# Stores of normalised rows and of the last base rows, and the scatters beside them: a change of the order in which they are sent

## The chip, the core and the metric

The kernel runs on one core of a Trainium2 chip. The metric is the time of one execution on the device, in microseconds (us). Its engines are TensorE (PE in the profile; PEld is its weight load), VectorE (DVE), ScalarE (ACT), GpSimd (POOL) and SyncE (SP). Each runs a program of its own, in order; semaphores hold the programs together. DMA transfers are issued by SyncE, ScalarE and GpSimd, and raise a semaphore by 16 when they have landed.

## What is computed

Four batches of 512 rows with 512 columns go through a sparse attention step and a mixture of experts. In short:

```python
xn  = layernorm(x)                                  # first residual branch
A   = sigmoid(sim) where sim >= its 153rd largest in the row, else 0
x1  = x + (1 - g) * xn + g * (A + A.T) / 2          # g = sigmoid(gamma_raw), sim from the context rows
xn2 = layernorm(x1)
logits = xn2 @ router_weight.T + router_bias        # 16 experts, the 4 best of each row
scores = softmax(top 4 of logits), 0 elsewhere
h   = (clip(up) + 1) * gate * sigmoid(1.702 * gate) # gate, up from xn2 @ gate_up_proj[e]
out = x1 + sum over e of scores[e] * (h @ down_proj[e] + down_proj_bias[e])
```

Each of the 2048 rows uses 4 of 16 experts, so there are 8192 pairs of a row and an expert.

## The kernel before

**Two stages.** The first works batch by batch (b = 0 to 3, 4 tiles of 128 rows each): attention, layer norm, router, ranks. The second works through tiles of 128 pairs sorted by expert, four to a lap; the first four (FROZEN) belong to expert 0.

**Three tables in device memory join the stages.** xn_d holds the normalised rows xn2, from which the second stage gathers. acc_d holds the base rows (x1 plus the summed bias of the experts), to which the second stage adds its results. slot_d holds for each slot of an expert's list the row's number and its score.

**What writes them.** SyncE sends xn2 of a batch to xn_d as one store of 1 MB (L327) and the base rows to acc_d as another (L329), in the loop over b. Both leave from one buffer: base_out is xn2. add_bias on VectorE (L1015) overwrites xn2 with the base rows, after a wait on xn2_out for the first store. ScalarE's norm of the next batch overwrites it again, after a wait on acc_out. GpSimd scatters the slots: 16 indirect DMAs of 128 pairs of words a batch (L395), all counted in one semaphore, scat. Batch 0 is scattered after the threshold search of batch 2, batch 1 after that of batch 3, batch 2 after the loop, and batch 3 after the first four gathers. At b = 3 SyncE waits for the first three batches of scatters and loads the slots of the four FROZEN tiles (L324, L325), ahead of the last store of xn2.

**SyncE after the loop.** It waits for the words of the tile table, loads them (L333), waits for all 64 scatters, loads the slots of tiles 4 to 6 (L340), and then loads the weights of the next experts (load_half: L306, L307, L310).

**GpSimd after the loop.** After gathers 0 to 3 (L435) and the scatters of batch 3 it waits for xn2_out and acc_out at 64, that is for all stores. Then come add 0 (L444), gather 4, add 1, gather 5, add 2, and from there one gather of tile T+2 and one add of tile T-1 a tile.

**TensorE in the second stage.** For tile T: half of gate_up, the transposes of tile T-1's hidden rows (tr_h, L831), the transposes of tile T+1's gathered rows (tr_x, L823), the other half of gate_up, and down of tile T-1. All products are at L841.

Of the kernel before, what the change touches and what calls it, by code (L numbers as in the profile page):

```python
# [4 lines left out]
P = 128  # L5
NB, N, H = 4, 512, 512
C = 128
HEADS = 4
E, TOP_K, D = 16, 4, 512
RT = N // P  # L10
NT = NB * RT
TOKENS = NB * N
# [16 lines left out]
EARLY = NB - 1  # L29
# [21 lines left out]
def xattn_moe_kernel(nc, x, ctx_in, wq, wk, gamma_raw, rw, rb, gup, gupb, dwn, dwnb, out):  # L51
# [15 lines left out]
    acc_d = nc.dram_tensor("acc_rows", [TOKENS + P, H], fp32, kind="Internal").ap()  # L67
# [3 lines left out]
    with ctx:  # L71
# [3 lines left out]
        def sem(name):  # L75
            return ctx.enter_context(nc.semaphore(name))
# [31 lines left out]
        payload = sb("payload", [P, NT * TOP_K, 2], u32)  # L108
# [109 lines left out]
        base_out = xn2  # L218
# [12 lines left out]
        S = {}  # L231
        for name in ("const_in", "ctx_in_s", "ctx_rest_in", "pad_out", "pool_c", "dve_c", "zeroed", "bd_in", "bd_high", "bd_split", "dense_high", "dense_split", "wT_ps", "wT_done", "gam_done",
                     "ctxT_ps", "ctxT_done", "q_ps", "k_ps", "qk_done", "s_ps", "s_done", "sig_done",
                     "a_done", "at_ps", "x1_done", "var1", "sd1", "aff1", "base_done", "var2", "sd2", "aff2",
                     "xn2_done", "xn2_out", "xt_ps", "xt_done", "logit_ps", "dl_done", "ex_done", "hot_done",
                     "rank_ps", "dense_done", "scT_ps", "scT_done", "bd_ps", "bo_done", "acc_out", "slots_done",
                     "payload_done", "scat", "chain", "words_done", "cnt_read", "table_in", "table_done", "guess_done", "counted", "moved", "ok_done", "ok_ps",
                     "raw_in0", "raw_in1", "hi_done", "lo_done", "xT_ps", "xh_done", "xl_done", "gu_ps", "gu_read", "gc_done", "sg_done",
                     "h_done", "hT_ps", "hh_done", "hl_done", "y_ps", "y_done", "added",
                     "gated", "fin", "all_added", "achain", "pchain", "turn"):  # L240
            S[name] = sem(name)
        x_in = [sem(f"x_in{b}") for b in range(NB)]
        gslot_in = [sem(f"gslot_in{k}") for k in range(UNROLL)]
        aslot_in = [sem(f"aslot_in{k}") for k in range(UNROLL)]
# [27 lines left out]
        @block.sync  # L272
        def _(sp):
            sp.dma_start(wq_sb[:], wq).then_inc(S["const_in"], 16)
            sp.dma_start(wk_sb[:], wk).then_inc(S["const_in"], 16)
            sp.dma_start(ctx_sb[:, 0:RT, :], ctx_v[:, 0:RT, :]).then_inc(S["ctx_in_s"], 16)
            sp.dma_start(rw_sb[:], rw).then_inc(S["const_in"], 16)
            sp.dma_start(rb_sb[:], rb.rearrange("(a e) -> a e", a=1).broadcast_to([P, E])).then_inc(S["const_in"], 16)
            sp.dma_start(gam[:, 0:1], gamma_raw.rearrange("(a e) -> a e", a=1).broadcast_to([P, 1])).then_inc(S["const_in"], 16)
            sp.dma_start(ctx_sb[:, RT:NT, :], ctx_v[:, RT:NT, :]).then_inc(S["ctx_rest_in"], 16)  # L280
            for b in range(NB):
                sp.dma_start(x_sb[:, b * RT:(b + 1) * RT, :], x_v[:, b * RT:(b + 1) * RT, :]).then_inc(x_in[b], 16)

            sp.wait_ge(S["zeroed"], 2)
            for row in (0, 32, 64):
                sp.dma_start(bd_raw[row:row + E, :], dwnb).then_inc(S["bd_in"], 16)

            sp.wait_ge(S["dve_c"], 3)
            sp.dma_start(slot_d.rearrange("(p a) t -> p a t", p=P), pad_rows.bitcast(u32)).then_inc(S["pad_out"], 16)
            sp.dma_start(xn_d[TOKENS:TOKENS + P, :], zero_rows).then_inc(S["pad_out"], 16)  # L290
            sp.dma_start(acc_d[TOKENS:TOKENS + P, :], zero_rows).then_inc(S["pad_out"], 16)
            sp.dma_start(xn_d[EARLY * N:TOKENS, :].rearrange("(r p) h -> p r h", p=P),
                         zero_rows.unsqueeze(1).broadcast_to([P, RT, H])).then_inc(S["pad_out"], 16)

            def load_half(e, h, bias_at, trio=0, j=0):
                gate_up, down, bias = (gup_v[e], dwn_v[e], gupb[e:e + 1, :]) if isinstance(e, int) else (
                    gup_v[bass.ds(e, 1)].rearrange("a p c d -> p (a c) d"),
                    dwn_v[bass.ds(e, 1)].rearrange("a p c d -> p (a c) d"), gupb[bass.ds(e, 1), :])
                done, at = S[f"raw_in{h}"], RAW[h] * (e if isinstance(e, int) else j)
                for c in range(HALF * h, HALF * (h + 1)):  # L300
                    if c % HALF:
                        if not isinstance(e, int):
                            sp.wait_ge(done, 3 * RAW[h] * trio + at)
                        elif e >= 2:
                            sp.wait_ge(done, at)
                    sp.dma_start(raw_w[:, c, 0:GU], gate_up[:, c, :]).then_inc(done, 16)  # L306
                    sp.dma_start(raw_w[:, c, GU:WIDE], down[:, c, :]).then_inc(done, 16)  # L307
                    at += 32
                    if c == 0:
                        sp.dma_start(bgu[:, bias_at, :], bias.broadcast_to([P, GU])).then_inc(done, 16)  # L310
                        at += 16

            load_half(0, 0, 0)
            load_half(0, 1, 0)
            for b in range(NB):
                rows = slice(b * N, (b + 1) * N)
                if b >= 2:

                    sp.wait_ge(S["lo_done"], HALF * (b - 1))
                    load_half(1, b - 2, 1)  # L320
                if b == EARLY:
                    sp.wait_ge(S["scat"], 16 * RT * TOP_K * EARLY)
                    for k in range(FROZEN):
                        sp.dma_start(gslot[:, k, :], slot_d[k * P:(k + 1) * P, :]).then_inc(gslot_in[k], 16)  # L324
                        sp.dma_start(aslot[:, k, :], slot_d[k * P:(k + 1) * P, :]).then_inc(aslot_in[k], 16)  # L325
                sp.wait_ge(S["xn2_done"], RT * (b + 1))
                sp.dma_start(xn_d[rows, :].rearrange("(r p) h -> p r h", p=P), xn2[:]).then_inc(S["xn2_out"], 16)  # L327
                sp.wait_ge(S["bo_done"], RT * (b + 1))
                sp.dma_start(acc_d[rows, :].rearrange("(r p) h -> p r h", p=P), base_out[:]).then_inc(S["acc_out"], 16)  # L329

            sp.wait_ge(S["words_done"], 1)
            for row in range(2):
                sp.dma_start(tile_tab[0:1, row, :], words[0:TABLE, row:row + 1]).then_inc(S["table_in"], 16)  # L333
            sp.wait_ge(S["table_in"], 32)
            sp.wait_ge(S["scat"], 16 * RT * TOP_K * NB)
            for T in range(1, UNROLL):
                k = (T + 3) % UNROLL
                sp.wait_ge(gathered[k], 16)
                tile = field(sp, word(sp, 1, T), "slots_3")
                sp.dma_start(gslot[:, k, :], slot_d[bass.ds(tile * P, P), :]).then_inc(gslot_in[k], 16)  # L340

            for e in range(2, min(4, E)):
                for h in range(2):
                    sp.wait_ge(S["lo_done"], HC * (e - 1) + HALF * (h + 1))
                    load_half(e, h, e % 3)
            with sp.Fori(1, (E - 1) // 3) as trio:
                for j in range(1, 4):
                    for h in range(2):
                        sp.wait_ge(S["lo_done"], HC * 3 * trio + (HC * (j - 1) + HALF * (h + 1)))
                        load_half(3 * trio + j, h, j % 3, trio, j)  # L350

            sp.wait_ge(S["all_added"], 1)
            sp.dma_start(out_v, acc_d[0:TOKENS, :]).then_inc(S["fin"], 16)
            sp.wait_ge(S["fin"], 16)

        @block.gpsimd
        def _(pool):
# [31 lines left out]
            def scatter(batches, count):  # L389
                for k in range(scattered[0], min(scattered[0] + count, batches * RT * TOP_K)):  # L390
                    if k == 0:
                        pool.wait_ge(S["pad_out"], 64)
                    if k % (RT * TOP_K) == 0:
                        pool.wait_ge(S["payload_done"], k // (RT * TOP_K) + 1)
                    pool.indirect_dma_start(slot_d, bass.IndirectOffsetOnAxis(slot_i[:, k:k + 1], 0),  # L395
                                            payload[:, k, :], None).then_inc(S["scat"], 16)
                    scattered[0] += 1


# [885 lines left out]
```

## Time and profile before

| | us |
|---|---|
| median of 3 runs | 932.94 (932.4 to 933.04) |
| the profiled execution, its own time | 935.29 |
| its span, first to last instruction | 933.4 |
| TensorE busy | 775.2 (83% of the span) |
| VectorE busy | 609.1 (65%) |
| ScalarE busy | 398.8 (43%) |
| GpSimd busy | 340.3 (36%) |
| mean granted TensorE clock | 0.887 of 2.4 GHz |

Rows are in microseconds from the start of the span, and ns where said. A timeline row gives start, duration, engine, line, operation, output<-inputs, count, and in brackets how long the engine was idle before it and what ended that. "us to landing" is from the issue of a DMA to its semaphore. In windows, a figure ahead of (x...) is busy time and that in the brackets a count of instructions.

### The profile page before, as it was taken

The numbers are of one execution on the slowest core, as the hardware profiler recorded it, in microseconds if no ns is written. First come the engines' busy times: TensorE is split into PE (matmuls) and PEld (weight loads), VectorE is DVE, ScalarE is ACT, GpSimd is POOL, SyncE is SP. The second block draws the span as 40 slices with busy tenths as digits, with TensorE's granted clock in tenths as the row PEclk, the third lists the DMA queues.
The fourth block names the chain that finished last, engine by engine and source line by source line (L and its number), as shares of the span: only waits on it lengthen the run. The fifth ranks groups of instructions, "written<-read, shape, count | busy, mean of one in ns | idle before, by whom it ended". The sixth has DMA issues, their size and how long they took to land.

```text
span 933.4 us, 16679 instructions
## 1 busy us (share of the span) xinstructions
PE 775.2 (83%) x3558; PEld 628.2 (67%) x3559; DVE 609.1 (65%) x1068; ACT 398.8 (43%) x659; POOL 340.3 (36%) x383
## 2 busy tenths in 40 slices
PE   4445472536989999999999999999999999999980
PEld 1124252526768888878888887887788878888870
DVE  4686788793756764875757767667766576684540
ACT  3957958513242523443333525433542245242220
POOL 1533475764642423242423323333333232323220
PEclk9656575555999999999999999999999999999995
DMA  8501050715155463665737476567647365633336
GB/s 275 198 0 46 3 74 16 181 44 160 46 138 135 109 164 62 167 169 149 200 74 205 124 171 171 113 196 213 182 107 202 68 179 120 182 65 52 61 57 191
DMA packets 70850, 118.34 MB, mean 127 GB/s; under 512 B 28886, under 2 KB 31190, under 8 KB 70678
## 3 DMA queue, kind: packets, MB, share of 16 engines
q1 hardware_dynamic: 32678, 78.68, 26.0%
q0 software_dynamic: 18336, 38.35, 21.5%
q10 hardware_dynamic: 19728, 0.15, 1.2%
q8 instruction: 34, 0.56, 0.2%
q14 instruction: 74, 0.61, 0.2%
HBM read 87.98 MB, written 33.36 MB: 130 GB/s over the span
## 4 chain that ended last, share of the span: by engine, by line
PE 61%; DMA 4%; POOL 4%; DVE 4%; issue 4%; ACT 2%; ACTq 1%; DVEq 1%; SPq 0%; POOLq 0%
PE gate_up_ps L841 34%; PE bank L841 20%; POOL slot_rows L395 3%; PE bank L823 3%; PE bank L831 3%; DMA xg<-xn_rows,gslot 3%; POOL acc_rows L444 1%; ACT w L654 1%; DMA slot_rows<-payload,slot_i 1%; PE gate_up_ps L738 1%; DMA acc_rows<-yb,aslot 1%; DVE hl L1024 1%; DMA gslot<-slot_rows 1%; DVE w L1061 0%; DVE hot L1151 0%
## 5 line engine op out<-in xcount | busy, mean ns | idle before, releaser
L841 PE MATMUL gate_up_ps<-w,xh 128*128 (+1 forms) x1152 | 363.9, 397 | 0.3 <-DVE xl L1019 0.3
L444 POOL DMA_INDIRECT acc_rows<-yb,aslot x72 | 125.4, 1742 | 422.5 <-ACT yb L636 409.4
L841 PEld LDWEIGHTS gate_up_ps<-w,xh 128*128 128x128 f32 x1152 | 212.5, 190 | 41.2 <-issue 0.5
L841 PE MATMUL gate_up_ps<-w,xl 128*128 (+1 forms) x576 | 226.2, 393 | 0.0
L841 PE MATMUL bank<-w,hh 128*128 (+1 forms) x576 | 180.3, 394 | 7.2 <-DVE hl L1024 6.8
L629 ACT ACTIVATE sg<-gc 128x512 f32<-128x512 f32 x72 | 45.6, 634 | 221.5 <-DVE gc L1034 221.5
L1030 DVE TENSOR_TENSOR gu<-gate_up_ps,bgu 128x1024 f32<-128x1024 f32 x72 | 88.1, 1224 | 70.1 <-PE gate_up_ps L841 69.5
L841 PEld LDWEIGHTS bank<-w,hh 128*128 128x128 f32 x576 | 107.8, 189 | 35.3 <-issue 13.7
L1024 DVE TENSOR_TENSOR hl<-bank,hh 128x512 fp32r<-128x512 f32 x72 | 49.6, 688 | 117.4 <-ACT hh L623 117.4
L841 PEld LDWEIGHTS gate_up_ps<-w,xl 128*128 128x128 f32 x576 | 108.7, 189 | 23.5
L1061 DVE TENSOR_TENSOR w<-raw_w,w 128x1536 f32 x56 | 96.2, 1759 | 26.7 <-issue 18.0
L841 PE MATMUL bank<-w,hl 128*128 (+1 forms) x288 | 112.7, 391 | 0.0
L623 ACT CAST hh<-bank 128x512 fp32r<-128x512 f32 x72 | 42.2, 586 | 160.2 <-PE bank L831 159.1
L435 POOL DMA_INDIRECT xg<-xn_rows,gslot x74 | 88.1, 1191 | 32.7 <-issue 21.3
L654 ACT CAST w<-raw_w 128x1536 f32 x56 | 79.9, 1474 | 6.2 <-issue 5.0
L395 POOL DMA_INDIRECT slot_rows<-payload,slot_i x64 | 65.0, 1016 | 32.0 <-issue 19.0
L526 ACT ACTIVATE junk<-sim,nguess 128x512 bf16<-128x512 f32 x96 | 67.9, 708 | 5.8 <-DVE nguess L958 3.3
L841 PEld LDWEIGHTS bank<-w,hl 128*128 128x128 f32 x288 | 54.4, 189 | 11.2
L636 ACT ACTIVATE yb<-bank,aslot 128x512 f32<-128x512 f32 x72 | 49.6, 689 | 23.6 <-PE bank L841 18.5
L1019 DVE TENSOR_TENSOR xl<-bank,xh 128x512 fp32r<-128x512 f32 x73 | 49.7, 681 | 4.9 <-ACT xh L616 4.9
L1044 DVE TENSOR_TENSOR hb<-h,sg 128x512 f32<-128x512 f32 x72 | 49.9, 693 | 2.7
L823 PE MATMUL bank<-ident,xg 128*128 128x128 f32 x292 | 45.0, 278 | 7.8 <-DMA xg<-xn_rows,gslot 7.7
(201 smaller groups left out, 816.8 us busy)
## 6 DMA issues: line engine op xcount, KB each, us to landing
raw_w<-_L_ffn_gate_up_proj_dram SPq DMA_DIRECT2D x64, 512.0 KB
raw_w<-in_L_ffn_down_proj_dram SPq DMA_DIRECT2D x64, 256.0 KB
bgu<-n_gate_up_proj_bias_dram SPq DMA_DIRECT2D x16, 512.0 KB
x_sb<-in_x_dram SPq DMA_DIRECT2D x4, 1024.0 KB, 11.7
xn_rows<-xn SPq DMA_DIRECT2D x4, 1024.0 KB, 9.8
acc_rows<-xn SPq DMA_DIRECT2D x4, 1024.0 KB, 4.8
xg<-xn_rows,gslot POOLq DMA_INDIRECT x74, 5.3
acc_rows<-yb,aslot POOLq DMA_INDIRECT x72, 5.0
```

What stands on the lines that cost most here:

```text
L395: pool.indirect_dma_start(slot_d, bass.IndirectOffsetOnAxis(slot_i[:, k:k + 1], 0), payload[:, k, :], None).then_inc(S["scat"], 16)
L435: pool.indirect_dma_start(xg[:, k, :], None, xn_d, bass.IndirectOffsetOnAxis(gslot[:, k, 0:1], 0)).then_inc(gathered[k], 16)
L444: pool.indirect_dma_start(acc_d, bass.IndirectOffsetOnAxis(aslot[:, k, 0:1], 0), yb[:, k % 2, :], None, compute_op=ALU.add).then_inc(S["ad ...
L526: nc.scalar.activation(junk[:, r, :], sim[:, b % 2, r, :], ACT.Sign, bias=nguess[:, b % 2, r:r + 1], accum_out=signs[:, b % 2, r:r + 1]).t ...
L654: nc.scalar.copy(w[:, bass.ds(buf, 1), 0, c, :].rearrange("p a d -> p (a d)"), raw_w[:, c, :]).then_inc(S["hi_done"], 1)
L823: last = T_(ps_x[:, c * P:(c + 1) * P], xg[:, k, c * P:(c + 1) * P], ident[:])
L841: last = nc.tensor.matmul(out_ps, lhs[:, rows], w[:, bass.ds(buf, 1), part, c, cols].rearrange("p a d -> p (a d)"), start=(m == 0), stop=( ...
L1019: V.tensor_tensor(xl[:, k % 2, :], ps_x[:], xh[:, k % 2, :].bitcast(fp32), ALU.subtract).then_inc(S["xl_done"], 1)
L1024: V.tensor_tensor(hl[:, k % 2, :], ps_h[:], hh[:, k % 2, :].bitcast(fp32), ALU.subtract).then_inc(S["hl_done"], 1)
L1030: V.tensor_tensor(gu[:], psG[k % 2][:], bgu[:, bass.ds(bias, 1), :].rearrange("p a d -> p (a d)"), ALU.add).then_inc(S["gu_read"], 1)
L1044: V.tensor_tensor(hb[:, k % 2, :], h1[:], sg[:], ALU.mult).then_inc(S["h_done"], 1)
L1061: V.tensor_tensor(w[:, bass.ds(buf, 1), 1, c, :].rearrange("p a d -> p (a d)"), raw_w[:, c, :], w[:, bass.ds(buf, 1), 0, c, :].rearrange(" ...
```

## The change

The one semaphore of the scatters becomes four, one for each batch. The store of normalised rows of batch 1 waits for the scatters of batch 0, and that of batch 2 for those of batch 1. The base rows of batches 0 to 2 are sent as before. The base rows of batch 3 are no longer sent in the loop: their store comes after the wait for batch 3's scatters and after the three slot loads of L340.

```diff
+        scat = [sem(f"scat{b}") for b in range(NB)]
...
                 if b == EARLY:
-                    sp.wait_ge(S["scat"], 16 * RT * TOP_K * EARLY)
+                    for done in scat[0:EARLY]:
+                        sp.wait_ge(done, 16 * RT * TOP_K)
                     for k in range(FROZEN):
                         sp.dma_start(gslot[:, k, :], slot_d[k * P:(k + 1) * P, :]).then_inc(gslot_in[k], 16)
                         sp.dma_start(aslot[:, k, :], slot_d[k * P:(k + 1) * P, :]).then_inc(aslot_in[k], 16)
                 sp.wait_ge(S["xn2_done"], RT * (b + 1))
+                if 1 <= b < EARLY:
+                    sp.wait_ge(scat[b - 1], 16 * RT * TOP_K)
                 sp.dma_start(xn_d[rows, :].rearrange("(r p) h -> p r h", p=P), xn2[:]).then_inc(S["xn2_out"], 16)
-                sp.wait_ge(S["bo_done"], RT * (b + 1))
-                sp.dma_start(acc_d[rows, :].rearrange("(r p) h -> p r h", p=P), base_out[:]).then_inc(S["acc_out"], 16)
+                if b < EARLY:
+                    sp.wait_ge(S["bo_done"], RT * (b + 1))
+                    sp.dma_start(acc_d[rows, :].rearrange("(r p) h -> p r h", p=P), base_out[:]).then_inc(S["acc_out"], 16)
...
-            sp.wait_ge(S["scat"], 16 * RT * TOP_K * NB)
+            sp.wait_ge(scat[EARLY], 16 * RT * TOP_K)
             for T in range(1, UNROLL):
                 k = (T + 3) % UNROLL
                 sp.wait_ge(gathered[k], 16)
                 tile = field(sp, word(sp, 1, T), "slots_3")
                 sp.dma_start(gslot[:, k, :], slot_d[bass.ds(tile * P, P), :]).then_inc(gslot_in[k], 16)
+            sp.wait_ge(S["bo_done"], NT)
+            sp.dma_start(acc_d[EARLY * N:TOKENS, :].rearrange("(r p) h -> p r h", p=P),
+                         base_out[:]).then_inc(S["acc_out"], 16)
...
-                                            payload[:, k, :], None).then_inc(S["scat"], 16)
+                                            payload[:, k, :], None).then_inc(scat[k // (RT * TOP_K)], 16)
```

## Rows read from the trace of the kernel before

**Rows 1.** The page's part 4: the chain that ended last, shares by engine.
```profile
PE 61%; DMA 4%; POOL 4%; DVE 4%; issue 4%; ACT 2%; ACTq 1%; DVEq 1%; SPq 0%; POOLq 0%
```

**Rows 2.** The chain in order of time, 217 to 268: start, duration, what.
```profile
217.02 4.82 DMA slot_rows<-payload,slot_i
...
224.60 3.73 DMA xg<-xn_rows,gslot
...
256.23 2.12 DMA slot_rows<-payload,slot_i
...
259.57 2.91 DMA gslot<-slot_rows
...
263.31 4.78 DMA xg<-xn_rows,gslot
```

**Rows 3.** The timeline of GpSimd: last scatters of batches 0 and 1, then batch 3.
```profile
137.21 0.96 POOL L395 DMA_INDIRECT slot_rows<-payload,slot_i  x1 [0.31 <-issue]
...
185.13 0.97 POOL L395 DMA_INDIRECT slot_rows<-payload,slot_i  x1 [0.30 <-issue]
...
251.90 1.48 POOL L395 DMA_INDIRECT slot_rows<-payload,slot_i  x1 [0.30 <-issue]
...
257.50 1.61 POOL L444 DMA_INDIRECT acc_rows<-yb,aslot  x1 [0.31 <-issue]
...
265.91 1.93 POOL L444 DMA_INDIRECT acc_rows<-yb,aslot  x1 [0.30 <-issue]
268.15 1.00 POOL L435 DMA_INDIRECT xg<-xn_rows,gslot  x1 [0.30 <-issue]
```

**Rows 4.** The timeline of TensorE: transposes of tiles 4 and 5.
```profile
268.13 1.12 PE L823 MATMUL bank<-ident,xg 128*128 128x128 f32 x4 [4.18 <-DMA xg<-xn_rows,gslot]
...
278.87 0.60 PE L823 MATMUL bank<-ident,xg 128*128 128x128 f32 x4
```

**Rows 5.** The timeline of SyncE's DMA issues, 241 to 267.
```profile
241.15 0.38 SPq L329 DMA_DIRECT2D acc_rows<-xn  x1
...
259.57 4.01 SPq L340 DMA_DIRECT2D gslot<-slot_rows  x3
266.42 0.34 SPq L306 DMA_DIRECT2D raw_w<-_L_ffn_gate_up_proj_dram  x1
```

**Rows 6.** DMA issues of single stretches; the last figure is us to landing.
```profile
acc_rows<-xn SPq DMA_DIRECT2D x1, 1024.0 KB, 4.3
acc_rows<-xn SPq DMA_DIRECT2D x1, 1024.0 KB, 5.2
acc_rows<-xn SPq DMA_DIRECT2D x1, 1024.0 KB, 6.2
xn_rows<-xn SPq DMA_DIRECT2D x1, 1024.0 KB, 15.3
xn_rows<-xn SPq DMA_DIRECT2D x1, 1024.0 KB, 13.5
xg<-xn_rows,gslot POOLq DMA_INDIRECT x1, 7.3
xg<-xn_rows,gslot POOLq DMA_INDIRECT x1, 5.2
acc_rows<-yb,aslot POOLq DMA_INDIRECT x1, 9.0
```

**Rows 7.** The timeline of VectorE: add_bias of batches 1 and 2, and hb.
```profile
161.18 1.29 DVE L1015 TENSOR_TENSOR xn<-bank,x 128x512 f32<-128x512 f32 x2
...
203.17 1.29 DVE L1015 TENSOR_TENSOR xn<-bank,x 128x512 f32<-128x512 f32 x2
...
251.84 0.69 DVE L1044 TENSOR_TENSOR hb<-h,sg 128x512 f32<-128x512 f32 x1
```

**Rows 8.** Groups by line, GpSimd: the scatters (busy us, mean ns, idle before).
```profile
L395 POOL DMA_INDIRECT slot_rows<-payload,slot_i x64 | 65.0, 1016 | 32.0 <-issue 19.0 <-DVE payload L1187 12.9
```

**Rows 9.** Busy time by window; behind POOL: granted clock, DMA share, GB/s.
```profile
269.00:270.00 1.00, 1.00 (x5) 0.81 (x4) 0.10 (x1) 0.59 (x1) 0.15 (x1) 0.50 0.96 207
```

More of the change, by code:

```diff
@@ L236, in xattn_moe_kernel @@
                      "rank_ps", "dense_done", "scT_ps", "scT_done", "bd_ps", "bo_done", "acc_out", "slots_done",
-                     "payload_done", "scat", "chain", "words_done", "cnt_read", "table_in", "table_done", "guess_done", "counted", "moved", "ok_done", "ok_ps",
+                     "payload_done", "chain", "words_done", "cnt_read", "table_in", "table_done", "guess_done", "counted", "moved", "ok_done", "ok_ps",
                      "raw_in0", "raw_in1", "hi_done", "lo_done", "xT_ps", "xh_done", "xl_done", "gu_ps", "gu_read", "gc_done", "sg_done",
```

## The prediction
> **What bounds the kernel now.** I read four views, in this order: the chain that ended last, then TensorE's and GpSimd's timelines around the change, then SyncE's issues with the landing times of their transfers. The chain by engine says that TensorE holds 61% of the span and DMA, GpSimd and VectorE 4% each [rows 1]. So from the first expert tiles on the end is set by TensorE's matmuls, and what an edit is worth is read at the few places where TensorE waits. The chain shows such a place [rows 2]: the last scatter of batch 3 is issued at 256.23 and lands 2.12 later, SyncE's first slot load of L340 follows at 259.57 and takes 2.91, the gather that needs it is issued at 263.31 and lands 4.78 later, at 268.09. TensorE's transposes of tile 4 (tr_x, L823) start at 268.13 after an idle of 4.18 whose end is that gather [rows 4]. TensorE is already stalled there, so anything that makes gather 4 later is paid in full.
>
> The second thing to see is GpSimd's order at that place [rows 3]. Its program is: the 16 scatters of batch 3, a wait for all four base stores (acc_out at 64), add 0, gather 4, add 1, gather 5. In the trace add 0 is issued at 257.50, 0.3 after the last scatter. It waited for nothing, because the fourth base store had been sent at 241.15 [rows 5] and had landed 4.3 later [rows 6].
>
> **The change part by part.**
>
> *Semaphores.* One counter becomes four, and one wait of SyncE at batch 3 becomes three in a row. The first two are met long before the third. No instruction moves; price 0.
>
> *The stores of normalised rows, batches 1 and 2 (L327).* Each now waits for the scatters of the batch before it. In the trace the last scatters of those two batches are issued at 137.21 and 185.13 [rows 3]. A scatter's own landing was 2.12 in one batch and 4.82 in another [rows 2], so the stores leave at 139.3 to 142.0 and at 187.3 to 190.0. Queued behind them on SyncE is only the base store of the same batch, which waits for add_bias in any case. The readers are add_bias on VectorE, at 161.18 and 203.17 [rows 7], and a wait of GpSimd that comes after the scatters of batch 2, at 217 [rows 2]. The two stores took 15.3 and 13.5 to land beside the scatters [rows 6]. Even if they took 13.5 alone, the second would land at 200.8 to 203.5. The cover is VectorE's work up to add_bias, and the price is 0 as long as the store takes less than 13 from 190.0. Without scatters around it I expect it to land sooner than it did.
>
> *Relief of the scatters.* Fewer bytes move beside them. Can that shorten the chain? The 64 scatters took 65.0 in all [rows 8], against 64 times 0.96 (the one at 137.21) = 61.4; so 3.6 is all that they could give back if every excess came from the stores. But the largest excesses do not go with a store: two scatters of batch 3 took 1.48 to 1.49, and the one that stands here ran at 251.90, 6 after the base store had landed, while VectorE ran hb<-h,sg at 251.84 [rows 3, 7]. I take 0, with 0 to 1.0 (both of those, 0.52 each) for the range. The landing of batch 3's last scatter, 2.12, is the shorter of the two that the chain shows, so nothing is to be had from it. A sentence of the Trainium skill bears on the choice (GPSIMD Engine Reference, section Specifications): GpSimd shares its SBUF interfaces with VectorE, and an instruction of VectorE with two SBUF inputs, as hb<-h,sg has, contends with it. By that the 0.5 stays; were it the store's, the sum would be up to 1.0 smaller. One of the two long scatters had no store beside it, so the trace leans to the rule.
>
> *The last base store.* This is the part that counts. It leaves its place behind the store of normalised rows and goes behind the words' tables, the landing of batch 3's scatters and the three slot loads of L340. Queued behind it on SyncE are the weight loads of expert 2, whose own wait ends at 266.42 [rows 5], so its issue costs them nothing. Who waits for it is GpSimd: add 0, and everything behind add 0. Step by step:
> - The slot loads of L340 start at 259.57 and end 4.01 later [rows 5], so the store is issued at 263.6 instead of 241.15, 22.4 later.
> - Landing: the base stores took 4.3 (batch 3, no loads near), 5.2 and 6.2 (batches 1 and 2, with weight loads sent within half a microsecond behind them) [rows 6]. Here the loads follow 2.8 behind. I take 4.8, between the first two. It lands at 268.4.
> - GpSimd wakes: 0.30 is its gap between issues [rows 3], and 0.83 passed between the landing of the slots and gather 4 (262.48 to 263.31) [rows 2]. I take 0.3, as the work behind the wait is known. Add 0 starts at 268.7.
> - Add 0 takes 1.61 (1.93 for add 1) [rows 3], and 0.3 follows. Gather 4 is issued at 270.6.
> - Landing of gather 4: the one at 268.15, sent 1.7 after the loads of 266.42, took 7.3, and the next one of the same loop 5.2 [rows 3, 5, 6]; the shortest gather of the chain took 3.73 [rows 2]. Here the loads are 4.2 old, so I take 5.2. It lands at 275.8 instead of 268.09.
>
> The sum is **+7.7 us**. TensorE's idle before tile 4 grows from 4.18 to about 12.
>
> **Does the 7.7 reach the end?** The restart on a lower clock is in the time already: the granted clock was 0.50, the 1.2 GHz level, at 269 to 270, after the idle of 4.18 [rows 9]. Tile 5 does not stall a second time: its transposes come at 278.87 now [rows 4], so at 286.6 then. Add 1 waits for add 0 to land; even with the 9.0 that add 1 took [rows 6], that is 277.7, add 1 ends at 279.3, and gather 5, issued at 279.6, lands at 284.8 with 5.2 (286.9 with 7.3). The later stalls sit in the tile loop, where add, gather, slot loads and weight splits are all released by earlier tiles' matmuls, so they move along with TensorE. The profiled execution has a span of 933.4 and a time of 935.29, 2.35 above the median of 932.94; a shift of 7.7 in its span is put on the median: **940.6 us**.
>
> **The rivals.**
> - *The late store meets the weight loads (a larger loss).* The store takes 6.2, the wake 0.83, add 0 1.93 and gather 4 7.3: 263.6 + 6.2 + 0.83 + 1.93 + 0.3 + 7.3 = 280.2, which is +12.1: 945.0. For it: the loads of 266.42 are sent before the store has landed. Against it: they come 2.8 behind, not right behind. Chance 0.10. A rule of the Trainium skill speaks for this end (DMA: Bandwidth & Descriptors, section Queues, rings and completion order): a DMA's semaphore write lands only after every earlier write of the same DMA engine, those of other queues too. The 15.3 and 13.5 of the stores beside scatters fit it. By it the store waits for what the loads wrote ahead of its last bytes, and with 6.2 alone the sum would be +9.1.
> - *The held store of batch 2 makes add_bias wait (slower by more, elsewhere).* If the scatters of batch 1 land 4.82 after issue and the store still takes 15.3, it lands at 205.3, against 203.17: +2.1 on top, 942.7. It decides once the landing passes 203.17. Against it: the scatters no longer run beside that store. Chance 0.04.
> - *Relief outweighs the wait (not slower).* The mechanism is the descriptors and small writes of the scatters, freed of the stores: at most 3.6 of issue time, and 2.7 if batch 2's last landing falls from 4.82 to 2.12. That is 6.3 in all, on the chain that leads to 236 and 256. With the central loss it leaves +1.4, 934.3, within 0.2%; only with the cheapest loss too (263.6 + 4.3 + 0.3 + 1.61 + 0.3 + 3.73 = 273.8, so +5.7) does it turn, to -0.6, 932.3. It decides where relief passes 7.7. Against it: batch 2's own base store and weight loads stay where they are. Chance 0.07, some 0.04 of it for a gain beyond what these rows can price.
> - *The base store's landing is hidden.* It would need gather 4 ahead of add 0 on GpSimd; the order of the rows is the other way. No chance of its own.
>
> **How the numbers follow.** The forecast has 0.79. Its low end is the cheapest loss with 1.0 of relief, +4.7: 937.6. Its high end and that of the first rival meet at 945.0. The range 937.6 to 945.0 holds the forecast, the first two rivals and leaves out the third. A difference under 0.2%, 1.9 us, cannot be told from no change here. Slower by more: 0.92. Within: 0.04. Faster: 0.04.
>
> **What would show it.** In the profile after: SyncE's L329-like store behind L340 near 263.6; add 0 near 268.7 with an idle of about 11 ahead of it that a DMA to acc_rows ends; gather 4 behind it near 270.6; TensorE's wait at L823 near 12 instead of 4.18; add_bias without a wait for the stores of normalised rows; scatters of 0.96 to 1.5 as now. The forecast is wrong if add 0 starts before 265, if the scatters of batch 3 end more than 2 earlier, or if a later stall of the tile loop shrinks by as much as tile 4's grows.

## The result, and the profile after

| | before | after |
|---|---|---|
| median, us | 932.99 (932.11 to 934.34) | 944.93 (942.51 to 946.1) |
| ratio of the times | | 1.0122 [1.0105, 1.0139] |
| the profiled execution, its own time | 935.29 | 944.01 |
| its span | 933.4 | 941.7 |
| mean granted TensorE clock | 0.887 | 0.883 |

The kernel is slower by 11.9 us in the medians, and by 8.3 in the spans of the two profiled executions. 940.6 was forecast. In the changed kernel GpSimd's and TensorE's lines have numbers 8 higher (L443 is the gather, L452 the add, L831 the transposes, L849 the products).

The page's part 4, the chain by engine, answers to [rows 1]:
```profile
PE 61%; issue 4%; DVE 2%; DMA 2%; ACT 1%; ACTq 1%; DVEq 1%; POOL 1%; POOLq 0%
```
TensorE's share is the same, so the loss is looked for at the places where TensorE waits.

SyncE's timeline of the changed kernel, its DMA issues (start, duration, engine, line, output<-input, count):
```profile
145.02 0.36 SPq L331 DMA_DIRECT2D xn_rows<-xn  x1
...
189.15 0.38 SPq L331 DMA_DIRECT2D xn_rows<-xn  x1
...
258.46 3.39 SPq L345 DMA_DIRECT2D gslot<-slot_rows  x3
261.91 0.53 SPq L347 DMA_DIRECT2D acc_rows<-xn  x1
266.31 0.35 SPq L307 DMA_DIRECT2D raw_w<-_L_ffn_gate_up_proj_dram  x1
```
The last base store (L347) stands behind the slot loads, at 261.91 instead of 241.15 [rows 5]. The landings of single issues, the last figure in us: the two held stores of normalised rows, the last base store, then add 0 and gather 4:
```profile
xn_rows<-xn SPq DMA_DIRECT2D x1, 1024.0 KB, 5.0
...
xn_rows<-xn SPq DMA_DIRECT2D x1, 1024.0 KB, 4.3
...
acc_rows<-xn SPq DMA_DIRECT2D x1, 1024.0 KB, 4.4
...
acc_rows<-yb,aslot POOLq DMA_INDIRECT x1, 7.5
xg<-xn_rows,gslot POOLq DMA_INDIRECT x1, 6.2
```
The held stores land in 5.0 and 4.3 where they took 15.3 and 13.5 [rows 6]. GpSimd's timeline, in brackets the idle time ahead and what ended it:
```profile
136.38 0.96 POOL L403 DMA_INDIRECT slot_rows<-payload,slot_i  x1 [0.30 <-issue]
...
255.12 0.96 POOL L403 DMA_INDIRECT slot_rows<-payload,slot_i  x1 [0.30 <-issue]
267.06 1.61 POOL L452 DMA_INDIRECT acc_rows<-yb,aslot  x1 [10.97 <-issue]
268.97 1.01 POOL L443 DMA_INDIRECT xg<-xn_rows,gslot  x1 [0.30 <-issue]
```
Between the last scatter and add 0 there is now an idle of 10.97, where 0.31 stood [rows 3], and gather 4 is behind it at 268.97. The profile names no releaser ("issue"), but add 0 starts 0.75 after the store landed (261.91 + 4.4 = 266.31). TensorE's timeline at tiles 4 and 5 (for the idle of 4.18 and the step to 278.87 see [rows 4]):
```profile
275.25 1.12 PE L831 MATMUL bank<-ident,xg 128*128 128x128 f32 x4 [11.41 <-DMA xg<-xn_rows,gslot]
...
286.66 0.60 PE L831 MATMUL bank<-ident,xg 128*128 128x128 f32 x4
```
The stall ahead of tile 4 grew from 4.18 to 11.41. What comes behind it, first in the chain of work, then in windows of 2 us (length, then busy time of PE, PEld, DVE, ACT, POOL; then granted clock, DMA share, GB/s):
```profile
268.97 6.24 DMA xg<-xn_rows,gslot
275.21 0.04 issue
275.25 1.12 PE bank L831 x4
276.37 4.55 PE gate_up_ps L849 x12
280.92 2.74 PE bank L849 x12
```
```profile
264.00:266.00 2.00, 0.00 (x0) 0.00 (x0) 2.00 (x2) 0.68 (x2) 0.00 (x0) 1.00 0.87 327
...
276.00:278.00 2.00, 2.00 (x7) 1.61 (x6) 0.69 (x1) 0.59 (x1) 1.70 (x2) 0.50 0.67 142
278.00:280.00 2.00, 2.00 (x6) 1.52 (x5) 0.00 (x0) 0.00 (x0) 0.22 (x1) 0.50 0.91 168
280.00:282.00 2.00, 2.00 (x10) 1.64 (x9) 1.04 (x1) 0.00 (x0) 0.00 (x0) 0.97 0.16 64
```
The 12 products behind the transposes take 4.55; the next 12, on full clock, 2.74. The clock stands at 0.50, the 1.2 GHz level, until about 280, after an idle of 11.41. In the first trace of before the same 12 products of gate_up took 3.88.

Set against the first trace of before, the starts of the transposes are 0.2 earlier at tile 0, 7.12 later at tile 4, 7.79 at tile 5, 7.95 at tile 6 and 7.88 at tile 72, and the span is 8.3 longer. So 7.1 comes from gather 4, 0.7 from the restart behind it, 0.1 from the whole tile loop, and 0.4 from the tail: 8.3. The medians say 11.9. The experiments ask whether the base store is all of it, by which road it reaches TensorE, and where the other 3.6 are.

### The profile page after: what moved, and what is told of

It reads as the page before. It is cut to its first block, busy times and chain, and to the rows that moved or that the text cites. A ratio compares the mean times of both kernels' runs of the same rounds, so it can differ in the third digit from the quotient of the medians.

```text
span 941.7 us, 16682 instructions
## 1 busy us (share of the span) xinstructions
PE 775.3 (82%) x3558; PEld 628.5 (67%) x3559; DVE 609.9 (65%) x1068; ACT 398.7 (42%) x659; POOL 337.9 (36%) x383
## 4 chain that ended last, share of the span: by engine, by line
PE 61%; issue 4%; DVE 2%; DMA 2%; ACT 1%; ACTq 1%; DVEq 1%; POOL 1%; POOLq 0%
PE gate_up_ps L849 35%; PE bank L849 20%; PE bank L831 3%; PE bank L839 3%; DMA xg<-xn_rows,gslot 1%; ACT w L662 1%; DVE hl L1032 1%; DVE w L1069 1%; POOL acc_rows L452 0%; DVE gu L1038 0%; DVEq L1064 0%; ACTq L617 0%; DVEq L255 0%; DVE h L1046 0%; ACTq L255 0%
## 5 line engine op out<-in xcount | busy, mean ns | idle before, releaser
L849 PE MATMUL gate_up_ps<-w,xh 128*128 (+1 forms) x1152 | 365.2, 398 | 0.3 <-DVE xl L1027 0.3
L452 POOL DMA_INDIRECT acc_rows<-yb,aslot x72 | 125.0, 1736 | 437.4 <-ACT yb L644 402.4
L849 PEld LDWEIGHTS gate_up_ps<-w,xh 128*128 128x128 f32 x1152 | 213.1, 190 | 41.5 <-issue 0.5
L849 PE MATMUL gate_up_ps<-w,xl 128*128 (+1 forms) x576 | 226.8, 394 | 0.0
L849 PE MATMUL bank<-w,hh 128*128 (+1 forms) x576 | 180.7, 395 | 7.7 <-DVE hl L1032 6.8
L849 PEld LDWEIGHTS bank<-w,hh 128*128 128x128 f32 x576 | 107.7, 189 | 36.3 <-issue 14.6
L849 PEld LDWEIGHTS gate_up_ps<-w,xl 128*128 128x128 f32 x576 | 109.1, 189 | 23.6
L849 PE MATMUL bank<-w,hl 128*128 (+1 forms) x288 | 112.8, 392 | 0.0
L443 POOL DMA_INDIRECT xg<-xn_rows,gslot x74 | 86.6, 1171 | 29.6 <-issue 21.3
L403 POOL DMA_INDIRECT slot_rows<-payload,slot_i x64 | 64.6, 1009 | 32.1 <-issue 18.7
L849 PEld LDWEIGHTS bank<-w,hl 128*128 128x128 f32 x288 | 54.5, 189 | 11.3
L831 PE MATMUL bank<-ident,xg 128*128 128x128 f32 x292 | 45.0, 277 | 15.4 <-DMA xg<-xn_rows,gslot 15.3
L1046 DVE SCALAR_TENSOR_TENSOR h<-uc,gc 128x512 f32<-128x512 f32 x72 | 50.0, 695 | 2.5
## 6 DMA issues: line engine op xcount, KB each, us to landing
x_sb<-in_x_dram SPq DMA_DIRECT2D x4, 1024.0 KB, 11.4
```

The lines of the kernel that those rows point to most:

```text
L443: pool.indirect_dma_start(xg[:, k, :], None, xn_d, bass.IndirectOffsetOnAxis(gslot[:, k, 0:1], 0)).then_inc(gathered[k], 16)
L452: pool.indirect_dma_start(acc_d, bass.IndirectOffsetOnAxis(aslot[:, k, 0:1], 0), yb[:, k % 2, :], None, compute_op=ALU.add).then_inc(S["ad ...
L831: last = T_(ps_x[:, c * P:(c + 1) * P], xg[:, k, c * P:(c + 1) * P], ident[:])
L849: last = nc.tensor.matmul(out_ps, lhs[:, rows], w[:, bass.ds(buf, 1), part, c, cols].rearrange("p a d -> p (a d)"), start=(m == 0), stop=( ...
L1046: V.scalar_tensor_tensor(out=h1[:], in0=uc[:], scalar=1.0, in1=gc[:], op0=ALU.add, op1=ALU.mult).then_inc(S["gated"], 1)
```

## Experiments

Each ratio, with its 95% interval, is against the kernel before, timed on the same chip beside it; that kernel's medians there were 935.08 (first four experiments), 932.77 (next four) and 935.3 (last three). The ratio is not exactly the quotient of the two medians. "Idle" is TensorE's idle ahead of tile 4's transposes.

**The base store alone.** The changed kernel without the hold of the stores of normalised rows:
```diff
-                if 1 <= b < EARLY:
-                    sp.wait_ge(scat[b - 1], 16 * RT * TOP_K)
```


> Only the last base store is moved; the stores of normalised rows are sent as in the kernel before (no wait for scatters). My theory, that the whole loss comes from add 0 and gather 4 standing behind the late base store: the same time as the changed kernel, +10 to +12.5 us over before (943 to 946), with TensorE idle 11 to 12 us ahead of tile 4's transposes. Rival, that the held stores of batches 1 and 2 carry some 3 us of the loss (the part of the median that the shift of 7 at tile 4 does not explain): +7 to +9.

944.67 (944.13 to 945.49), ratio 1.0099 [1.0081, 1.0117]; idle 11.36; the store at 263.43. The stall and the median are those of the change, without the other half. The difference of the medians is 9.6, just under the +10 that was expected and above the +9 of the rival; the interval overlaps with that of the change.

**The stores of normalised rows alone.** The kernel before with the four semaphores and the hold; the last base store stays in the loop:
```diff
+                if 1 <= b < EARLY:
+                    sp.wait_ge(scat[b - 1], 16 * RT * TOP_K)
```


> Only the stores of normalised rows of batches 1 and 2 wait for the scatters; the last base store is sent in the loop as before. My theory: 0 within 0.2% (931 to 935), no wait of add_bias, stores landing in 4 to 6 us instead of 13.5 to 15.3, TensorE idle about 4.2 ahead of tile 4. Rival, held stores cost: +2 to +4 (935 to 937). Rival, relief of the scatters: -1 to -3 (930 to 932), the scatters of batch 1 ending 0.3 us or more earlier against the store of batch 0.

937.03 (930.89 to 938.85), ratio 1.0003 [0.9982, 1.0025]: no gain or loss beyond some 2 us either way. GpSimd's scatters and TensorE's tile 4 in this run:
```profile
L399 POOL DMA_INDIRECT slot_rows<-payload,slot_i x64 | 64.6, 1009 | 32.1 <-issue 19.0 <-DVE payload L1191 13.0
```
```profile
268.71 0.66 PE L827 MATMUL bank<-ident,xg 128*128 128x128 f32 x4 [2.32 <-DMA xg<-xn_rows,gslot]
```
The 64 scatters take 64.6, as in the changed kernel, against 65.0 [rows 8]. The stores land in 4.3 each. The scatters gain nothing by it that can be told from chance: in the second trace of before, further down, with the stores sent as before, they took 64.1. The idle is only 2.32 with the same order as before, so the 4.18 is not a constant of that order. Its windows, columns as above:
```profile
268.00:270.00 2.00, 1.29 (x7) 1.16 (x8) 1.43 (x2) 0.58 (x1) 1.61 (x2) 0.85 0.47 48
270.00:272.00 2.00, 2.00 (x7) 1.52 (x6) 0.69 (x1) 0.00 (x0) 0.00 (x0) 0.50 1.05 275
```
After this idle the clock falls to 0.50 all the same, while the products run.

**Gathers 4 and 5 ahead of the wait for the stores.** The change, with GpSimd's order altered:
```diff
+            for T in range(2, FROZEN):
+                gather(T + 2, (T + 2) % UNROLL)
             pool.wait_ge(S["acc_out"], 16 * NB)
...
-                if T + 2 >= FROZEN:
-                    gather(T + 2, (T + 2) % UNROLL)
```


> The changed kernel, but GpSimd issues gathers 4 and 5 ahead of its wait for the base stores; the base store stays as late as in the change. My theory, that the price runs through GpSimd's order (base store, add 0, gather 4): the loss is gone, 932 to 935; gather 4 issued near 262, TensorE idle 3 to 5 ahead of tile 4, add 0 still near 267. Rival, that the late store costs by its traffic beside the weight loads or by late adds: still +4 or more (937 and up).

937.59 (934.49 to 941.29), ratio 1.0027 [1.0009, 1.0045]. The idle is 1.60 and tile 5 comes at 275.86, 3.0 earlier than before. So the late store reaches TensorE through gather 4, as the theory says. Add 0 stands behind gather 5 here, and the profile names the store as what it waits for:
```profile
270.08 1.63 POOL L452 DMA_INDIRECT acc_rows<-yb,aslot  x1 [3.34 <-DMA acc_rows<-xn]
```
But some loss is left where none was expected: tile 6 comes at 291.59, 3.1 later than in the first trace of before. The stall has moved.

**The late store ahead of the slot loads.** The change, with the base store right behind the wait for batch 3's scatters:
```diff
             sp.wait_ge(scat[EARLY], 16 * RT * TOP_K)
+            sp.wait_ge(S["bo_done"], NT)
+            sp.dma_start(acc_d[EARLY * N:TOKENS, :].rearrange("(r p) h -> p r h", p=P),
+                         base_out[:]).then_inc(S["acc_out"], 16)
             for T in range(1, UNROLL):
...
-            sp.wait_ge(S["bo_done"], NT)
-            sp.dma_start(acc_d[EARLY * N:TOKENS, :].rearrange("(r p) h -> p r h", p=P),
-                         base_out[:]).then_inc(S["acc_out"], 16)
```


> The changed kernel, but the last base store goes out right behind the landing of batch 3's scatters, ahead of the three slot loads of L340 instead of behind them (about 4 us earlier). My theory: add 0 near 262.7, gather 4 near 264.6 landing near 269.6, so +1 to +3 over before (934 to 936), and TensorE idle 5 to 6. Rival, that traffic and not the order counts: within 1.5 us of the changed kernel (943 and up).

940.59, ratio 1.0059 [1.0036, 1.0083]: between before and after, as expected in direction, but 5.5 above before where 1 to 3 were expected; the idle is 7.84 where 5 to 6 were. GpSimd's timeline says why:
```profile
263.85 1.61 POOL L452 DMA_INDIRECT acc_rows<-yb,aslot  x1 [6.24 <-DMA gslot<-slot_rows]
265.76 2.44 POOL L443 DMA_INDIRECT xg<-xn_rows,gslot  x1 [0.30 <-issue]
```
Gather 4 starts 3.2 earlier than in the change, but takes 2.44 instead of 1.01 and lands after 6.91. It starts while VectorE runs its weight split (w<-raw_w,w, from 263.89 for 3.42). Add 0 follows the store here too, which landed at 263.04 (258.84 + 4.2), although the profile names a slot load.

**The kernel before again**, unchanged, with a second trace:

> The kernel before, unchanged, for a second trace: how much its own stall ahead of tile 4 varies from execution to execution (4.18 us in the first trace; 2.32 in the trace with only the stores of normalised rows held). My theory, that the part of the loss which the shift of 7 at tile 4 leaves open lies in the kernel before, whose executions differ at this stall while those of the change do not: a stall between 2 and 5 us, and the span differs from 933.4 by about as much as the stall from 4.18. Rival, that executions differ elsewhere (tile loop, weight stalls): the stall is 4.0 to 4.4 and the span differs all the same.

932.98 (927.37 to 935.37), ratio 1.0 [0.9978, 1.0022]; profiled time 931.28, span 929.2. GpSimd and TensorE:
```profile
262.49 1.01 POOL L435 DMA_INDIRECT xg<-xn_rows,gslot  x1 [4.31 <-ACT yb L636]
263.81 2.46 POOL L444 DMA_INDIRECT acc_rows<-yb,aslot  x1 [0.30 <-issue]
```
```profile
265.84 0.66 PE L823 MATMUL bank<-ident,xg 128*128 128x128 f32 x4 [1.81 <-DMA xg<-xn_rows,gslot]
```
And its windows, columns as above:
```profile
264.00:266.00 2.00, 0.19 (x2) 0.16 (x2) 2.00 (x2) 0.88 (x2) 2.00 (x1) 1.00 0.45 131
266.00:268.00 2.00, 2.00 (x12) 1.70 (x12) 1.78 (x3) 0.59 (x1) 1.27 (x2) 1.00 0.65 73
```
The same kernel stalls for 1.81 here instead of 4.18, the clock stays at 1.00 where [rows 9] have 0.50, and tile 5 comes at 274.96, 3.9 earlier. A difference of this size is what was missing. The stall is a little under the 2 to 5 expected, and the spans differ by 4.2, more than the 2.4 by which the stalls do: the clock adds the rest.

**Gathers 4 to 6 ahead.** My theory for the moved stall was that only gathers held behind adds matter. So gather 6 goes ahead too:
```diff
+            for T in range(2, FROZEN + 1):
+                gather(T + 2, (T + 2) % UNROLL)
             pool.wait_ge(S["acc_out"], 16 * NB)
...
-                if T + 2 >= FROZEN:
-                    gather(T + 2, (T + 2) % UNROLL)
...
-            for T in range(FROZEN, UNROLL * SURE):
+            add(FROZEN - 1, (FROZEN - 1) % UNROLL)
+            for T in range(FROZEN + 1, UNROLL * SURE):
```


> The changed kernel with gathers 4, 5 and 6 ahead of GpSimd's wait for the base stores. With only 4 and 5 ahead the stall had moved to tile 6, whose gather stood behind adds 0 to 2, each waiting for the one before to land. My theory, that the late store costs only through gathers queued behind adds: no stall at tile 6, TensorE's tiles 7 on at or ahead of the kernel before, 0 to -4 us against it (931 to 935). Rival, that the late adds themselves hold TensorE (its down products wait for the result buffers that the adds free): a stall of 3 or more stays at tiles 6 to 8, +2 and up.

935.72, ratio 1.0029 [1.0009, 1.0048]: that theory falls. Gather 6 is issued at 263.41, and tile 6 still comes late, at 289.44. The chain of work in this run:
```profile
267.63 7.63 DMA acc_rows<-yb,aslot
...
275.37 0.09 ACT yb L645
...
275.97 1.46 ACT w L652
...
280.80 0.69 DVE hl L1033
281.49 0.34 issue
281.83 4.60 PE bank L850 x12
```
TensorE's row at its end:
```profile
281.83 0.83 PE L850 MATMUL bank<-w,hh 128*128 x2 [4.36 <-DVE hl L1033]
```
Add 0, late behind the store, lands at 275.26. ScalarE's scale_y of tile 2 waits for it, because it overwrites the result buffer that add 0 reads; ScalarE's weight split stands behind scale_y, then come VectorE's half of the split and hl, and TensorE's down of tile 3 waits 4.36 for that. This is the rival's road: a late base store is paid twice, at gather 4 and, where that is mended, at ScalarE's buffer. In the change itself the second price is covered by the longer stall: add 0 lands at 274.56 (267.06 + 7.5), and scale_y of tile 2 starts at 283.75, behind TensorE's products and not behind add 0.

**The kernel before with gathers 4 and 5 ahead of add 0.** The edit of GpSimd's order above, applied to the kernel before:

> The kernel before, all stores as in it, with gathers 4 and 5 ahead of the wait for the base stores and of add 0. Expected from the trace with the gathers ahead in the change (slot load landed in 1.7 instead of 2.9 us with no add beside it, gather 4 issued in 0.98 instead of 2.30): gather 4 near 262.3, a stall of 1 to 3 ahead of tile 4, -1 to -4 us against before (929 to 933.5). Rival, adds that start 7 us later hold gather 6: a stall at tile 6 that gives it back, 0 to +3.

934.14 (927.18 to 937.72), ratio 1.0017 [0.9994, 1.0039]: nothing that can be measured, where 1 to 4 less were expected. The one trace, with an idle of 0.94 and a span of 925.2, is of the fastest of the twelve executions.

**The kernel before, words of the tile table read early.** SyncE reads the three words ahead of its wait for the scatters:
```diff
+            tiles = [field(sp, word(sp, 1, T), "slots_3") for T in range(1, UNROLL)]
             sp.wait_ge(S["scat"], 16 * RT * TOP_K * NB)
...
-                tile = field(sp, word(sp, 1, T), "slots_3")
+                tile = tiles[T - 1]
```


> The kernel before; SyncE reads the three words of the tile table ahead of its wait for batch 3's scatters instead of behind it, which takes 1.2 us (258.37 to 259.57) off the chain to gather 4. Theory: the stall ahead of tile 4 falls by about 1, -0.5 to -1.5 us, less than these runs can tell apart; the slot load follows the landing within 0.2 us. Rival: the gather still starts where VectorE's split of weights and add 0 let it, and nothing is gained.

931.15 (928.33 to 939.09), ratio 0.999 [0.9966, 1.0015], idle 0.87: unclear.

**The change again**, on another chip:

> The changed kernel, unchanged, for a second trace and a second ratio. My theory, that its executions agree more than those of the kernel before because the late base store and not the slot load sets gather 4: a stall of 11 to 12 ahead of tile 4 again, the low granted clock until some 5 after the restart, times within 4 us of each other, +9.5 to +12 against before. Rival, that the first trace of the change was as lucky as the first trace of before was not: a stall off by 2 or more from 11.4.

945.6, ratio 1.0120 [1.0097, 1.0143]; store at 263.79, landing 4.2, add 0 at 268.82, gather 4 at 270.74, idle 11.78, 4.54 for the 12 products behind it. The change's stall repeats.

**Words read early, again:**

> The kernel before with the words of the table read ahead of the wait for scatters, once more, to narrow its interval: its trace had a stall of 0.87 and no fall of the granted clock. Theory: more of its executions escape the fall of the clock at tile 4, -1 to -2.5 us against before. Rival: no difference, 0 to -0.5.

936.18, ratio 1.0016 [0.9996, 1.0036]. The 1 to 2.5 less that were expected did not come. This time the slot load of tile 4 took 4.04 to land, gather 4 came at 264.52, 0.26 after VectorE's split had begun, and took 2.38; the idle is 4.13. The edit alone gives nothing.

**Both edits on the kernel before** (words read early, gathers 4 and 5 first):

> The kernel before with both edits: words of the table read ahead of the wait for scatters, and gathers 4 and 5 ahead of add 0. Theory: stall ahead of tile 4 under 1 us in every execution, -2 to -4 us against before. Rival, that adds 0 to 2, now some 5 us later and each waiting for the one before to land, hold ScalarE's result buffers or gather 6 in some executions, as in the change with its gathers ahead: 0 to +2.

932.7 (930.7 to 934.61) beside 935.3 for the kernel before: ratio 0.9972 [0.9955, 0.9990]. That is 2.6 less in the medians, as expected, though the idle is 1.02 and not under 1. It beats both kernels, before only by a little. GpSimd and TensorE:
```profile
262.96 0.98 POOL L436 DMA_INDIRECT xg<-xn_rows,gslot  x1 [4.37 <-DMA gslot<-slot_rows]
264.25 0.96 POOL L436 DMA_INDIRECT xg<-xn_rows,gslot  x1 [0.30 <-issue]
265.51 2.11 POOL L445 DMA_INDIRECT acc_rows<-yb,aslot  x1 [0.30 <-issue]
```
```profile
266.36 0.66 PE L824 MATMUL bank<-ident,xg 128*128 128x128 f32 x4 [1.02 <-DMA xg<-xn_rows,gslot]
```
Both gathers start ahead of the split (264.36), and the slow issue, 2.11, falls on add 0, for which nothing at this place waits.

Ten traces together, by the idle ahead of tile 4. The third column is the time of the 12 products of gate_up behind tile 4's transposes, the fourth the step from tile 4's transposes to tile 5's:

| trace | idle | 12 products | tile 4 to 5 |
|---|---|---|---|
| words read early | 0.87 | 2.76 | 9.14 |
| gathers 4, 5 ahead of add 0 | 0.94 | 2.77 | 9.14 |
| before again | 1.81 | 2.75 | 9.12 |
| stores of normalised rows alone | 2.32 | 4.34 | 10.71 |
| words read early, again | 4.13 | 3.67 | 10.50 |
| before, first trace | 4.18 | 3.88 | 10.74 |
| store ahead of the slot loads | 7.84 | 3.67 | 10.51 |
| base store alone | 11.36 | 4.73 | 11.60 |
| the change | 11.41 | 4.55 | 11.41 |
| the change again | 11.78 | 4.54 | 11.40 |

In the other three traces (both edits, idle 1.02; gathers ahead in the change, 1.60 and 1.76) the step is 9.12 to 9.14. So in all thirteen it is 9.1 up to an idle of 1.81 and 10.5 to 11.6 from 2.32 on, and where windows of those traces are shown, the granted clock falls to 0.50.

## Why the prediction was right and where it was off

**The mechanism: right.** The last base store goes behind the slot loads, GpSimd's wait for acc_out holds add 0, add 0 holds gather 4, and TensorE waits for gather 4. The stall of about 12 that was foreseen is 11.41 and 11.78. The base store alone gives the stall (11.36) and the median (944.67) of the change; gathers 4 and 5 taken past the wait bring the idle to 1.60.

**The terms up to gather 4: right within 0.6 in sum, by luck in part.** The store was issued 1.7 earlier than foreseen (261.91 against 263.6, as the last scatter was 1.1 earlier and the slot loads 0.6 shorter in this execution). It landed in 4.4 (4.8 foreseen), GpSimd woke in 0.75 (0.3), and gather 4 landed in 6.24 (5.2). That gives 7.1 instead of 7.7: 2.1 too much and 1.5 too little nearly cancel. The 1.1 is no relief: in two other traces with late stores the last scatter was at 256.47 and 256.62, and in two of before at 256.23 [rows 2] and 255.29.

**The stores of normalised rows: price 0, relief 0, both right.** The hold alone has a ratio of 1.0003. One bound was too narrow: the first held store left at 145.02, not by 142.0, because batch 0's scatters had all landed only 8.6 after the last was issued at 136.38, beyond the 2.12 to 4.82 that were used. Landing in 5.0, at 150.02, it was still early for add_bias of its batch at 160.32; the second landed at 193.45, and add_bias starts at 202.21 without a wait.

**The step that failed: "The restart on a lower clock is in the time already".** It is so only for an execution of before that has fallen to 0.50, and even there the longer stall costs 0.7 more (4.55 against 3.88 for the 12 products). In the second trace of before the clock did not fall at all. Against that trace the change's stall starts tile 4 9.41 later (275.25 - 265.84), the transposes take 0.46 more (1.12 against 0.66) and the 12 products 1.80 more (4.55 against 2.75): 11.67, and tile 5 is 11.70 later (286.66 - 274.96).

**With it fell "a shift of 7.7 in its span is put on the median".** The profiled execution of before was 2.35 above the median, and that was carried along as a constant. The second trace puts most of it at the stall: its idle is 1.81 instead of 4.18, and its execution 1.7 below the median instead of 2.35 above. The transposes of tile 4 start 2.29 later than in the second trace, 0.82 because gather 4 was issued later (263.31 against 262.49) and 1.47 because it landed later (4.78 against 3.31). Change and before, trace against trace, differ by 7.8 to 11.7 at tile 5; the differences of the medians are 11.9, 9.6 (base store alone) and 10.3 (the change again). How many executions of before stall long and how many short was not counted, so the split of the median's 11.9 between the two is argued from two traces of before, not shown.

**Why before varies at this place.** Gather 4 and VectorE's weight split start within 0.6 of each other. The first trace of before, GpSimd and then VectorE:
```profile
263.31 2.30 POOL L435 DMA_INDIRECT xg<-xn_rows,gslot  x1 [4.19 <-DMA gslot<-slot_rows]
```
```profile
262.97 3.43 DVE L1049 TENSOR_TENSOR w<-raw_w,w 128x1536 fp32r<-128x1536 f32 x2 [1.39 <-ACT w L643]
```
Here the split began at 262.97, gather 4 0.34 later, and it took 2.30 to issue. In the second the gather began 0.57 ahead of the split and took 1.01, and add 1, which began 0.75 after it, 2.46. The Trainium skill (GPSIMD Engine Reference, section Specifications) says that GpSimd's SBUF interfaces are shared with VectorE and that VectorE's instructions with two SBUF inputs contend, which the split is; the runs agree: 2.30, 2.44 and 2.38 for gathers that started beside it, 0.96 to 1.01 for those that started ahead of it in the second trace of before and in the version with both edits, or after it in the change. The size follows what is left of the instruction that the issue begins beside. The split is two instructions of 1.75 each: a gather 0.34 into the first took 2.30, one 1.14 into it (gathers 4 to 6 ahead, at 263.41) 1.44, and one 1.68 into it (words read early, at 264.85) 1.01. Beside hb, which lasts 0.69, gathers took 1.31 and 1.46 (at 259.52 with gathers 4 and 5 first, at 261.21 with words read early).

**The rivals.** The late store did not meet the weight loads: it landed in 4.4, having moved in 264 to 266 (327 GB/s), and the loads were issued at 266.31. In the run with the base store alone and in the change again they were issued 0.6 ahead of its landing, and it still took 4.4 and 4.2; in the two versions of the change with gathers ahead, which left beside it too, it took 5.5. That this rival gave 945.0, near the result, is a coincidence of sums; its road was a longer landing, and the loss came from the restart and the shorter stall of before. So it is luck that 944.93 lies within the forecast's range, 0.07 under an upper end that was this rival's; the sum itself, 940.6, is 4.3 short. The held store did not make add_bias wait. The relief did not come. The chances have a slip: the forecast and the two rivals of a larger loss add to 0.93, where 0.92 stands for slower by more.

## What to carry to other kernels

Before a store is moved behind other work, follow its semaphore: to who waits for it, to what is queued behind that waiter, and to every buffer that the delayed work gives free; here one store was paid at a gather and, with that mended, again at ScalarE's result buffer. Where TensorE's stall is a few us, the restart behind it is a term of its own, and one profiled execution may not stand for the median: take two traces before a shift is added to it. Indirect loads that TensorE needs belong ahead of accumulations that nothing near waits for, and their issue ahead of a VectorE instruction that slows it; here it took both edits for a gain, of 0.3%, and neither alone showed one.

## What was not expected of the hardware

- A 1 MB store beside scatters took 15.3 and 13.5 to land, alone 4.3 to 5.0, and the scatters were no faster without it (64.6 in the change and with the hold alone; 65.0 and 64.1 in the two traces of before).
- A scatter of 128 pairs of words landed in 2.1 and 4.8 on the chain of before, but batch 0's had all landed only 8.6 after the last issue in the change, and 10.5 (138.72 to 149.25) with the hold alone. What held them stays open.
- An indirect DMA's issue on GpSimd went from 1.0 to as much as 2.5 when it began beside a VectorE instruction on 128x1536 with two inputs; it grew by about what was left of that instruction.
- The 12 products behind a short stall do not follow its length: 4.34 after 2.32, 3.67 after 7.84, 4.5 to 4.7 after 11.4 to 11.8. What decides between them was not tried.
